# Gated recurrence on eight cores: reordering ScalarE's and VectorE's work within a pair, and storing the last two pairs without accumulation

## The diff under test

ScalarE does `retained(k)` and `take_high(k)` ahead of all four sigmoids of the next pair, where `retained` stood between them and `take_high` behind the next pair's exponential. The split of the second group of x goes behind the first pair's sigmoids on ScalarE, and behind the first sum on VectorE. VectorE does both scans of a pair ahead of the next pair's sum, and `weigh(k)` behind that sum. The candidates' results all come behind the last pair's `weigh`. The last pair but one is finished like the last: VectorE adds its base, and one plain store writes it. The third group's and fourth group's late loads stay first and become last of three; the candidate weights go between them.

```diff
-LATE_W = 2
+LATE_W = 1
+LATE_GROUP = {2: 0, 3: 2}
...
-            for k in range(last):
+            for k in range(near):
                 store_base(k)
+            g, q = divmod(near, GROUP_PAIRS)
+            sp.wait_ge(near_ready, 1)
+            sp.dma_start(out[g, :, 2 * q : 2 * q + 2, :], info_of(near)).then_inc(near_stored, 16)
...
-            for k in range(last):
+            for k in range(near):
                 add_info(k)
...
-            split_second()
             act.wait_ge(bias_loaded, 16)
             act.wait_ge(consts_ready, 7)
             gates(0, 0)
             gates(0, 1)
+            split_second()
             load_log()
             recip(0)
             for k in range(PAIRS - 1):
                 load_sigmoid()
+                retained(k)
+                if k < LATE:
+                    take_high(k)
                 if k + 1 == RAW_SLOT:
                     act.wait_ge(w_low_ready, W_CHUNKS)
                 gates(k + 1, 0)
-                retained(k)
                 gates(k + 1, 1)
                 load_log()
                 recip(k + 1)
-                if k < LATE:
-                    take_high(k)
             retained(last)
...
+            def finish_near():
+                dve.wait_ge(info_summed, near + 1)
+                dve.wait_ge(x_added[near], 16)
+                t = flat(info_of(near))
+                nc.vector.tensor_tensor(t, t, flat(state[:, near % 2, :, :]), ALU.add).then_inc(near_ready, 1)
...
-            second_low()
             dve.wait_ge(consts_ready, 7)
             dve.wait_ge(bias_loaded, 16)
             sum_gates(0)
+            second_low()
             for k in range(PAIRS):
                 norm_forget(k)
                 norm_input(k)
-                if k >= 1:
-                    weigh(k - 1)
                 decay_base(k)
+                decay_left(k)
                 if k < last:
                     sum_gates(k + 1)
-                    decay_left(k)
-            result(0)
-            decay_left(last)
-            result(1)
-            weigh(last)
-            for k in range(2, last):
+                weigh(k)
+            for k in range(last):
                 result(k)
+            finish_near()
             for j in range(2):
                 gate_candidate(last, j)
                 sum_last(j)
                 finish_last(j)
...
-                    pe.wait_ge(low_added[u // HC - 2], 16)
+                    pe.wait_ge(low_added[LATE_GROUP[u // HC]], 16)
```

More of the change, by code:

```diff
@@ L93, in build @@
         x_added = [sem(f"x_added{k}") for k in range(PAIRS)]
-        base_stored = [sem(f"base_stored{k}") for k in range(PAIRS - 1)]
-        info_added = [sem(f"info_added{k}") for k in range(PAIRS - 1)]
+        base_stored = [sem(f"base_stored{k}") for k in range(PAIRS - 2)]
+        info_added = [sem(f"info_added{k}") for k in range(PAIRS - 2)]
+        near_stored = sem("near_stored")
         last_stored = [sem(f"last_stored{j}") for j in range(2)]
@@ L115, in build @@
         info_summed = sem("info_summed")
+        near_ready = sem("near_ready")
         last_ready = sem("last_ready")
         last = PAIRS - 1
+        near = last - 1
         last_g, last_q = divmod(last, GROUP_PAIRS)
@@ L168, in late @@
                 return w_cand, flat(wc_high[:, :, :]), flat(wc_low[:, :, :])
-            return x[n], flat(x_high[:, 2 + n, :, :]), flat(x_low[:, 2 + n, :, :])
+            g = 2 if n == 0 else 3
+            return x[g - 2], flat(x_high[:, g, :, :]), flat(x_low[:, g, :, :])
         SPLITS = [0, KC] + list(range(1, KC)) + list(range(KC + 1, W_CHUNKS))
@@ L209, in _ @@
                 ).then_inc(last_stored[j], 16)
-            for k in range(last):
+            for k in range(near):
                 sp.wait_ge(base_stored[k], 16)
                 sp.wait_ge(info_added[k], 16)
+            sp.wait_ge(near_stored, 16)
             for j in range(2):
@@ L591, in program @@
         nc,
-        dram("x", (LATE_W, P, KC * TOK)),
+        dram("x", (GROUPS - 2, P, KC * TOK)),
         dram("x_rows", (GROUPS, P, KC, ROW)),
@@ L607 @@
     rows = np.pad(xs, [(0, 0)] * 5 + [(1, 0)]).reshape(CORES, GROUPS, P, KC, ROW)
-    late = np.ascontiguousarray(xs[:, 2:]).reshape(CORES, LATE_W, P, KC * TOK)
+    late = np.ascontiguousarray(xs[:, 2:]).reshape(CORES, GROUPS - 2, P, KC * TOK)
     gates = np.stack([np.asarray(L0_cond_W_f), np.asarray(L0_cond_W_i)])
```

## The program it belongs to

```python
# x: 128 sequences x 128 steps x 512;  h0 = cond_1024: 128 x 512
f = sigmoid(x @ Wf.T + bf);  i = sigmoid(x @ Wi.T + bi)
s = f + i + 1e-8
fn = f / s;  inn = i / s
cand = x @ Wh.T + bh
logc = cumsum(log(fn + 1e-8), axis=time)
scaling = exp(logc[last] - [0, logc[:-1]])        # product of what comes at and after a step
hidden = cumsum(scaling * inn * cand, axis=time) + exp(logc) * h0
out = x + hidden
```

## Baseline

| what | us |
|---|---|
| time, median of 3 runs | 147.85 |
| profiled execution: its own time | 147.63 |
| profiled execution: span of the slowest core (six) | 145.8 |
| spans of the eight cores | 144.1 to 145.8 |
| busy: TensorE, VectorE, ScalarE, GpSimd | 135.8, 113.8, 80.6, 35.7 |
| TensorE's waits after its warm-up, longest | 0.7 |
| TensorE's last piece on the chain of waits, end | 134.90 |
| `norm_forget` of pairs 0 to 7 (L398), start | 28.45, 38.07, 49.49, 60.98, 72.47, 82.16, 91.85, 101.53 |
| VectorE's first `gate_candidate` (L444), start | 107.16 |
| VectorE's last instruction (L467), start and duration | 141.58, 0.69 |

### One profiled run, no edit

How to read it: one execution, slowest core, us unless ns; L and a number is a source line. 1 busy time by engine, 2 the same in 40 slices (tenths; PEclk the granted TensorE clock), 3 DMA queues, 4 the chain that set the end, 5 groups by cost and what they waited for, 6 DMA issues and landing times.

```text
span 145.8 us, 1835 instructions; the slowest of 8 cores (144.1 to 145.8 us)
## 1 busy us (share of the span) xinstructions
PE 135.8 (93%) x588; PEld 109.4 (75%) x588; DVE 113.8 (78%) x88; ACT 80.6 (55%) x88; POOL 35.7 (24%) x40
## 2 busy tenths in 40 slices
PE   6799999999999999999999999999999999999700
PEld 2388788888888888888888888888888888888500
DVE  0332918369949958967999999999999999999980
ACT  3352849996996997998796996986300000000000
POOL 7000027003322421620703406107022022222200
PEclk9999999999999999999999999999999999999995
DMA  2999805991839949958963751734538969699996
GB/s 70 201 252 307 312 29 169 285 348 63 131 50 234 247 76 199 264 105 180 270 132 145 116 174 9 136 145 41 123 130 136 122 54 145 126 136 153 118 120 204
DMA packets 6489, 22.81 MB, mean 156 GB/s; under 512 B 976, under 2 KB 976, under 8 KB 5584
## 3 DMA queue, kind: packets, MB, share of 16 engines
q0 software_dynamic: 3024, 14.22, 54.4%
q1 hardware_dynamic: 3456, 8.48, 17.6%
HBM read 14.77 MB, written 7.93 MB: 156 GB/s over the span
## 4 chain that ended last, share of the span: by engine, by line
PE 88%; DVE 3%; DMA 3%; issue 2%; ACT 1%; DVEq 0%; ACTq 0%
PE logits L565 26%; PE logits L563 26%; PE logits L564 26%; PE logits L534 10%; DMA x_tile<-x_rows_dram 3%; DVE retain L459 2%; DVE retain L444 1%; DVE retain L467 1%; ACT wg_high L298 0%; ACT x_high L281 0%; DVEq L465 0%; DVEq L464 0%; DVEq L457 0%; DVEq L439 0%; DVEq L436 0%
## 5 line engine op out<-in xcount | busy, mean ns | idle before, releaser
L565 PE MATMUL logits<-x_high,wg_low 128*128 128x512 f32 x108 | 42.0, 389 | 0.0
L563 PE MATMUL logits<-x_high,wg_high 128*128 128x512 f32 x108 | 42.0, 389 | 0.0
L564 PE MATMUL logits<-x_low,wg_high 128*128 128x512 f32 x108 | 42.0, 389 | 0.0
L563 PE MATMUL logits<-x_high,wc_high 128*128 128x512 f32 x64 | 24.9, 389 | 0.0
L564 PE MATMUL logits<-x_low,wc_high 128*128 128x512 f32 x64 | 24.9, 389 | 0.0
L565 PE MATMUL logits<-x_high,wc_low 128*128 128x512 f32 x64 | 24.9, 389 | 0.0
L411 DVE TENSOR_TENSOR_SCAN state<-retain,start_at 128x1032 f32<-128x1032 f32 x8 | 18.5, 2306 | 8.2 <-ACT retain L323 8.2
L563 PEld LDWEIGHTS logits<-x_high,wg_high 128*128 128x128 f32 x108 | 20.3, 188 | 4.3 <-issue 0.2
L565 PEld LDWEIGHTS logits<-x_high,wg_low 128*128 128x128 f32 x108 | 20.3, 188 | 4.3
L564 PEld LDWEIGHTS logits<-x_low,wg_high 128*128 128x128 f32 x108 | 20.3, 188 | 4.2
L243 POOL DMA_DIRECT2D state<-x_rows_dram x8 | 6.9, 864 | 53.4 <-DVE state L411 53.4
(11 more groups left out here) (44 smaller groups left out, 158.6 us busy)
## 6 DMA issues: line engine op xcount, KB each, us to landing
state<-x_rows_dram POOLq DMA_DIRECT2D x8, 516.0 KB, 6.3
out_dram<-state SPq DMA_DIRECT2D x7, 516.0 KB, 2.6
out_dram<-state POOLq DMA_DIRECT2D x4, 516.0 KB, 6.6
weight<-w_gates_dram SPq DMA_DIRECT2D x8, 256.0 KB, 8.7
x_high<-x_dram POOLq DMA_DIRECT2D x2, 1024.0 KB, 8.8
x_low<-x_dram POOLq DMA_DIRECT2D x2, 1024.0 KB, 10.1
out_dram<-retain POOLq DMA_DIRECT2D x3, 516.0 KB, 6.4
x_tile<-x_rows_dram SPq DMA_DIRECT2D x4, 258.0 KB, 8.5
```

Source lines behind the costliest of these rows:

```text
L563: nc.tensor.matmul(bank[:, :], high, xh, start=c == 0, stop=False)
L564: nc.tensor.matmul(bank[:, :], high, xl, start=False, stop=False)
L565: done = nc.tensor.matmul(bank[:, :], low, xh, start=False, stop=c == KC - 1)
```

## Measured

Slower: a run takes 2.2% more time than it did.

| | before | after |
|---|---|---|
| time at the full clock, us | 147.62 to 148.17, median 147.85 | 150.86 and 151.48 |
| ratio of these times, 95% interval | | 1.0223 [1.0174, 1.0271] |
| profile: span of the slowest core | 145.8 (core 6) | 149.1 (core 1) |
| first `norm_forget`, start | 28.45 | 28.55 |
| first to last `norm_forget` (gates) | 73.08 | 76.28 |

The times compared are those of executions in which TensorE's granted clock was 0.96 or more on all cores; in four of the changed kernel's six it was 0.82 on some cores, and the time was 165.9 to 166.6 us. Seen on all eight cores, the gates took 73.04 to 73.15 us before and 76.28 to 76.31 after, and the last store 2.88 to 3.82 and 2.37 to 2.71. The kernel became slower by 3.0 to 3.3 us; the interval of the ratio holds the 2% line, so whether it is slower by more than 2% stays open.

The account below looks back on a forecast made before the run. VectorE was taken to set the end: getting through the gates, its remaining work, then the store. Last norm_forget +2.4, tail +0.6 and store -1.0 gave +2.0, so 149.8 us, range 148.2 to 151.6.

Parts of the forecast that it names:

- The scan in the chain: Gates, late pairs: backward scan ahead of the sum +2.2 us, weigh in the log's shadow -1.1; about 10.8 a pair.
- ScalarE's copy out of the way: Gates, pairs with take_high: its 1.9 us now lies beside the scans, so they take 10.8 us instead of 11.5.
- The start: Before the first norm_forget: gains some 0.4 us, as the first sigmoids no longer stand behind the split.
- The tail: VectorE after the last norm_forget: weigh -1.1, near pair's addition +1.3, wait for retained +0.4; together +0.6 us.
- The store: After VectorE's end: last stores took 4.3 us beside accumulating DMAs; with the last accumulation gone, 1.0 us is given back.
- The sum: Whole kernel: last norm_forget +2.4, tail +0.6, store -1.0, together +2.0 us, so 149.8 us.
- TensorE's end: TensorE hardly waits, is done at 134.90 us and doesn't set the kernel's end.
- its banks would still come free in time: TensorE still finds its banks free, with about 0.5 us to spare at the first candidate bank used again.
- The other side: Earlier retained gives 9.7 us pairs throughout, start gains 1, stores 1.5; ends at 144.8 us; faster by over 2%: 0.05.

## Looking back

### Why the prediction was right in its cause and short in three terms

The forecast was 149.8 us (148.2 to 151.6), a slowdown of 2.0 us; the changed kernel took 150.86 and 151.48 us, in the upper part of the range, and its span grew by 3.3 us (145.8 to 149.1). The main cause is the backward scan (`decay_left`) ahead of the next pair's sum. ScalarE can't begin the next log before that sum, so the scan's 2.2 us went from the shadow of log and exponential into the chain in which VectorE and ScalarE take turns. With this one swap undone in the changed kernel, the time was 148.00 and 149.74 us, the gates (from the first `norm_forget` to the last) took 73.4 us instead of 76.3, and the tail (VectorE's work from the last `norm_forget` on, 41.8 us) was unchanged.

- **The scan in the chain: right, 0.4 us short over the gates.** I forecast 10.8 us a pair where a late pair took 9.69, from +2.2 for the scan and -1.1 for `weigh`. Measured: 10.77 in the first two pairs and 10.95 in the other five, as `weigh` gave back only 0.93 in these: VectorE's wait for ScalarE's addition of eps (`retained`) grew from 0.26 to 0.46. The kernel before with VectorE's new order alone took 11.88 us a pair and 13.68 with ScalarE's extra copy (`take_high`), where ScalarE's early addition isn't there to soften it.
- **ScalarE's copy out of the way: right.** Three pairs that had taken 11.4 to 11.5 us took 10.8 to 10.95 and gained 1.7 together; the four others lost 4.9. ScalarE's part alone, on the kernel before, gained: 146.73 us against 148.00, ratio 0.9926 [0.9896, 0.9956]. So the change joins a small gain on ScalarE with a larger loss on VectorE.
- **The start: wrong step.** I took 0.4 us off, as the first sigmoids no longer stand behind the split of x. The first product after the exponential started at 28.55 us (28.45 before) on the slowest cores; the medians of eight cores were 28.00 and 28.04, so nothing was gained. ScalarE did the sigmoids first and then the split, but the split still stood ahead of the log's table load; moved, not removed. ScalarE's timeline after shows it, last sigmoid, split, table load, log:

```profile
22.33 0.70 ACT L316 ACTIVATE weight<-logits,bias 128x512 f32<-128x512 f32 x1
22.90 1.93 ACT L295 CAST x_high<-state 128x2048 fp32r<-128x2048 f32 x1
24.84 1.28 ACT L341 ACT_TABLE_LOAD   x1
26.14 1.15 ACT L323 ACTIVATE total<-total,eps 128x1024 f32<-128x1024 f32 x1
```

- **The tail: right in kind, 0.5 us short.** I gave it +0.6 (one `weigh` gone, one addition new, a wait for `retained`); it grew by 1.07, from 40.74 to 41.81. The near pair's addition cost 1.41 where I had 1.3: with it, 3.63 us pass from the start of the last full scan to the next product, without it 2.22. Where `weigh` had filled 1.14 us of waiting, 0.53 of waiting came in its place, and `weigh` directly behind the scan that feeds it started 0.19 later than the sum had behind the same scan. VectorE's new order alone, on the kernel before and so without the addition, gave a tail of 40.37, which puts the order at -0.4 and the addition at +1.4.
- **The store: right on the slowest cores, its size not isolated.** I gave back 1.0 us; from VectorE's end to the span's end it was 3.53 before and 2.46 after. The half-pair stores landed in 2.2 us instead of 4.3 where no accumulating DMA of the near pair ran beside them. So tail and store cancel here, +1.07 and -1.07. The store's gain varies: medians of eight cores were 3.54 before and 2.55 after, but 2.70 with the swap undone (plain store too) and 3.12 with ScalarE's part alone (accumulation), so it is 0.4 to 1.0 us. The run that put the accumulation back can't settle it, as TensorE set the end there at a clock of 0.82.
- **The sum.** +0.1 (start) +3.2 (gates) +1.07 (tail) -1.07 (store) = +3.3, against -0.4 +2.8 +0.6 -1.0 = +2.0.
- **TensorE's end: misread, without harm here.** I gave 134.90 us, the last TensorE piece on the chain of waits. The timeline shows its last matmul ending at 137.61. VectorE ended 4.7 us later, so the sum still holds; but there was less to win than I thought. That its banks would still come free in time was right: after the change it waits only at its start, at most 1.2 us. With ScalarE's part alone VectorE came to within a unit's work of TensorE's end (TensorE 137.73, VectorE 141.35), and the time fell by 0.7% instead of the 3% that I expected of that run.
- **The other side didn't come.** The fast outcome I weighed had ScalarE's early addition let the pairs run at 9.7 us throughout, for 144.8 us in all. Undoing the swap didn't give that either: with `weigh` behind the backward scan VectorE filled the late pairs (9.75 us), and the pairs with the copy took 11.4 to 11.6. With ScalarE's part alone, where `weigh` of the pair before stands between products and forward scan, they took 9.33 and 10.4 to 10.6. So the new place of `weigh`, behind the sum, costs as well once the swap is undone: `norm_forget` then waits for `weigh`, some 0.4 us a late pair. That is read from two kernels that differ in more than this; no run moves `weigh` alone.

The Trainium skill, "Perfetto Trace Analysis", section "Identifying the Most-Contended Engine", says to optimize the engine with the highest occupancy first, but to judge TensorE by its weight loads' busy share and its share of peak FLOPs, not by its matmuls' busy share. The matmuls were busy 93% before, the weight loads 75% and VectorE 78%: with the weight loads VectorE stands first, and the trace agrees in so far as VectorE ended 4.7 us after TensorE. (No run here gives its share of peak FLOPs.) What no share shows is the order within VectorE: the swap moved the profiled time by 2.9 us and left VectorE's busy time at 115.4 and 115.7 us, TensorE's at 135.8 and 136.3.

### What to carry to other kernels

When two engines take turns, list what stands between one's result and the other's next start; work that the other engine doesn't wait for belongs behind that handover, and each instruction moved ahead of it costs its length per turn, less what leaves the same stretch, however idle its engine is elsewhere. Work that is moved costs what it now precedes: ask of each new place who waits right behind it. And take an engine's end from its timeline, not from the last piece that a chain of waits shows of it.

### What the runs showed of the hardware

In the changed kernel the pairs from the third on took 10.95 us, the first two 10.77. From the third on ScalarE's addition of eps waits on two more semaphores and the forward scan on one more, all long since reached. The addition started 0.20 us after the product's end instead of 0.09, the scan 0.25 after the addition instead of 0.18. That these met waits took the 0.18 us a pair is inferred; no run took them away.

GpSimd's copy of 8 elements on each of 128 partitions took from 0.24 to 2.2 us, by what VectorE was doing. Before, and then after, the copy with the backward scan beside it, each row from its engine's timeline:

```profile
35.57 2.20 POOL L226 COPY start_at<-cond 128x8 f32<-128x8 f32 x1
```

```profile
35.48 2.30 DVE L421 TENSOR_TENSOR_SCAN total<-retain,ones_at 128x1032 f32<-128x1032 f32 x1
```

```profile
34.61 1.08 POOL L236 COPY start_at<-cond 128x8 f32<-128x8 f32 x1
```

```profile
33.41 2.28 DVE L431 TENSOR_TENSOR_SCAN total<-retain,ones_at 128x1032 f32<-128x1032 f32 x1
```

Both copies end with the scan (37.77 and 37.78; 35.69 and 35.69), however late they began; the first copy after the change, at 22.28 with VectorE idle, took 0.24 us. The Trainium skill, "SBUF — State Buffer", section "Who interferes with whom", says that a VectorE instruction with two SBUF inputs contends with a GpSimd instruction that reads SBUF; these rows agree, and show that here, with the scan begun first, it was GpSimd that waited. It set nothing in this kernel, as the copy is wanted a pair later.
